# A feed-forward tile's transposes issued ahead of the preceding tile's second product, with the split rows in two places and VectorE's low parts ahead of its result

## The diff under test

Each engine's order of a step is changed, and what it needs with it. TensorE does the transposes of tile k - 2 behind the first product and the rows, and then the results of tile k - 3. ScalarE does the high parts of tile k - 2 at the end of its step, VectorE the low parts of tile k - 2 behind the mean of tile k and ahead of the result of tile k - 3; its centred rows stand ahead of the mean. The split rows alternate between two places by `t % 2`, and ScalarE waits for the second product of two tiles back (`o_mm`, which starts at 1 now). The transposes, high and low parts of tile 0 and the mean of tile 2 move into `drain`.

```diff
--- before.py
+++ after.py
@@ -163,7 +163,12 @@
             return qq[t % 4 // 2][:, :, :, :].rearrange("p h j e -> p (h j e)")[:, t % 2 * HID:(t % 2 + 1) * HID]
 
         f_xb = probs[:, 0, :, :, :].rearrange("p s j c -> p (s j c)").rearrange("p (t d) -> p t d", d=D)
-        ht_hi, ht_lo = (y[:, 0:2, :].rearrange("p j t -> p (j t)") for y in (y_hi, y_lo))
+        def ht_hi(t):
+            return y_hi[:, t % 2 * 2:t % 2 * 2 + 2, :].rearrange("p j t -> p (j t)")
+
+        def ht_lo(t):
+            return y_lo[:, t % 2 * 2:t % 2 * 2 + 2, :].rearrange("p j t -> p (j t)")
+
         f_out = pt[:, :, :].rearrange("p a (b d) -> p (a b) d", d=D)
 
         psum = ExitStack()
@@ -697,7 +702,9 @@
                 if active(n, t):
                     for h in range(2):
                         act.wait_ge(th_mm, n * 8 + (2 * t + h + 1))
-                        act.activation(ht_hi[:, 512 * h:512 * h + 512], ps_th[h][:, :], ACT.Copy).then_inc(th_hi, 1)
+                        if not isinstance(n, int) or t >= 2:
+                            act.wait_ge(o_mm, n * 4 + (1 + t - 1))
+                        act.activation(ht_hi(t)[:, 512 * h:512 * h + 512], ps_th[h][:, :], ACT.Copy).then_inc(th_hi, 1)
 
             def centre(n, t):
                 if active(n, t):
@@ -718,10 +725,10 @@
                     act.activation(hid(t), hid(t), ACT.Gelu, accum_out=h_sum[:, t % 4:t % 4 + 1]).then_inc(gelu_done, 1)
 
             def step(n, k):
-                transposed_hi(n, k - 3)
                 centre(n, k - 1)
                 rows_hi(n, k + 1)
                 gelu(n, k)
+                transposed_hi(n, k - 2)
 
             def drain():
 
@@ -740,6 +747,7 @@
                 centre(0, 1)
                 gelu(0, 2)
                 rows_hi(0, 3)
+                transposed_hi(0, 0)
 
             batch_ring(act, body, drain, lambda: weight_hi_part(3))
             tile_loop(act, step, 3)
@@ -751,7 +759,7 @@
 
             for i, (s, n) in enumerate((*((x, 1) for x in job_free), (score_free, 2), (exp_done, 2), (rec_ready, 1), (norm_done, 2),
                          (pt_mm, 3), (pt_done, 1), (y_mm, 2), (y_hi_done, 2), (y_free, 1),
-                         (tx_free, 1 + EARLY), (tx_mm, EARLY), (tx_hi, EARLY), (th_free, 2), (z_free, 2), (o_free, 1), (x_loaded, 16),
+                         (tx_free, 1 + EARLY), (tx_mm, EARLY), (tx_hi, EARLY), (th_free, 2), (z_free, 2), (o_free, 1), (o_mm, 1), (x_loaded, 16),
                          *((x, 16) for x in stored))):
                 dve.memset(gate[:, 8 + i:9 + i], 0.0).then_inc(s, n)
             dve.memset(kt[:, T:KPAD], 0.0)
@@ -1011,8 +1019,8 @@
                 if active(n, t):
                     for h in range(2):
                         dve.wait_ge(th_hi, n * 8 + (2 * t + h + 1))
-                        dve.tensor_tensor(ht_lo[:, 512 * h:512 * h + 512], ps_th[h][:, :],
-                                          ht_hi[:, 512 * h:512 * h + 512].bitcast(F32), ALU.subtract)\
+                        dve.tensor_tensor(ht_lo(t)[:, 512 * h:512 * h + 512], ps_th[h][:, :],
+                                          ht_hi(t)[:, 512 * h:512 * h + 512].bitcast(F32), ALU.subtract)\
                             .then_inc(th_free, 1)
 
             def hidden(n, t):
@@ -1036,7 +1044,7 @@
 
             def result(n, t):
                 if active(n, t):
-                    dve.wait_ge(o_mm, n * 4 + (t + 1))
+                    dve.wait_ge(o_mm, n * 4 + (1 + t + 1))
                     dve.wait_ge(scale2_ready, n * 4 + (t + 1))
                     dve.wait_ge(xb_ready, n * 4 + (t + 1))
                     dve.wait_ge(stored[t % 4], n * 16 + (16 + 16 * (t // 4)))
@@ -1052,13 +1060,13 @@
                                              in1=gain1[:, :], op0=ALU.subtract, op1=ALU.mult).then_inc(xm_ready, 1)
 
             def step(n, k):
-                mean(n, k - 1)
-                transposed_lo(n, k - 3)
                 hidden(n, k)
                 rows_lo(n, k + 1)
                 variance(n, k - 1)
+                centred_rows(n, k + 2)
+                mean(n, k)
+                transposed_lo(n, k - 2)
                 result(n, k - 3)
-                centred_rows(n, k + 2)
 
             def drain():
 
@@ -1083,6 +1091,8 @@
                 rows_lo(0, 3)
                 centred_rows(0, 4)
                 lo_part(DRAIN, AFTER, AFTER_JOBS[3])
+                mean(0, 2)
+                transposed_lo(0, 0)
 
             def last_moments():
                 for job in AFTER_JOBS:
@@ -1277,15 +1287,15 @@
                     pe.wait_ge(o_free, n * 4 + (t + 1))
                     for h in range(2):
                         pe.wait_ge(th_free, n * 8 + (2 + 2 * t + h + 1))
-                        last = ternary_matmul(ps_o[:, 0:D], [(ht_hi[:, i * P:(i + 1) * P], ht_lo[:, i * P:(i + 1) * P],
+                        last = ternary_matmul(ps_o[:, 0:D], [(ht_hi(t)[:, i * P:(i + 1) * P], ht_lo(t)[:, i * P:(i + 1) * P],
                                                               t2T[:, i, :]) for i in range(4 * h, 4 * h + 4)],
                                               first=h == 0, final=h == 1)
                     last.then_inc(o_mm, 1)
 
             def step(n, k):
-                transposed(n, k - 3)
                 hidden(n, k)
                 rows(n, k + 1)
+                transposed(n, k - 2)
                 results(n, k - 3)
 
             def drain():
@@ -1310,6 +1320,7 @@
                 rows(0, 3)
                 job_product(DRAIN, AFTER, AFTER_JOBS[3])
                 all_taken_out(pe)
+                transposed(0, 0)
 
             batch_ring(pe, body, drain)
             tile_loop(pe, step, 3)
```

## The program it belongs to

```python
def _L0_ffn_ref(x, ln1_g, ln1_b, w1, b1, ln2_g, ln2_b, w2, b2):
    h = layer_norm(x, ln1_g, ln1_b)
    h = jnp.einsum('bsd,hd->bsh', h, ternary_quant(w1)) + b1
    h = jax.nn.gelu(h, approximate=False)
    h = layer_norm(h, ln2_g, ln2_b)
    out = jnp.einsum('bsh,dh->bsd', h, ternary_quant(w2)) + b2
    return out
x = L0_attn_X
x = x + _L0_attn_ref(_layernorm(x, axis=-1), L0_attn_Wq, L0_attn_Wk, L0_attn_Wv, L0_attn_Wo)
x = x + _L0_ffn_ref(_layernorm(x, axis=-1), L0_ffn_ln1_g, L0_ffn_ln1_b, L0_ffn_w1, L0_ffn_b1, L0_ffn_ln2_g, L0_ffn_ln2_b, L0_ffn_w2, L0_ffn_b2)
```

## Baseline

| | |
|---|---|
| median of 3 | 659.59 us (659.17 to 660.31) |
| the profiled execution | 659.23 us, span 657.4 us |
| granted TensorE clock | 0.997 of full speed |
| busy in the whole span | TensorE 94%, ScalarE 76%, VectorE 72%, GpSimd 46% |
| second part, one tile | 4.86 us: first product 1.85, rows 0.22, results 1.92, transposes 0.87 |
| VectorE, one tile | product taken out 1.28, low rows 0.42, variance 0.21, result 0.48, centred rows 0.76, mean 0.14, low parts 1.27 |
| ScalarE, one tile | high parts 1.09, centre 1.15, squares 1.06, high rows 0.36, GELU 1.06 |
| GpSimd, one tile | multiply by the gain 2.41, residual with bias 0.74, power 0.74 |

### Its profile

The page is one execution under the profiler, slowest core; times in us unless marked ns, Lnnn a source line. Parts: engine busy times, 40 slices in busy tenths (PEclk is TensorE's granted clock), DMA queues, the critical chain, the costliest instruction groups (busy, mean ns, idle before and its releaser), DMA issues.

```text
span 657.4 us, 16799 instructions
## 1 busy us (share of the span) xinstructions
PE 617.6 (94%) x4860; PEld 521.8 (79%) x4860; DVE 472.1 (72%) x2315; ACT 502.3 (76%) x1610; POOL 305.4 (46%) x350
## 2 busy tenths in 40 slices
PE   1878999999999999999999999999998999999996
PEld 1656787888878878888887878878777999999995
DVE  5468778757766775776776687666657888888884
ACT  3276867877786787777779678668787999999994
POOL 1133335244343343334343342545336877878773
PEclk9998999999999999999999999999999999999999
DMA  7144201000000100100010010003000000000010
GB/s 200 36 125 167 80 7 46 8 5 27 22 0 15 38 0 5 33 16 4 17 33 0 5 37 12 6 19 105 2 1 8 25 31 24 24 32 24 24 34 32
DMA packets 23601, 21.87 MB, mean 33 GB/s; under 512 B 4928, under 2 KB 22800, under 8 KB 23568
## 3 DMA queue, kind: packets, MB, share of 16 engines
q1 hardware_dynamic: 21664, 18.85, 9.4%
q10 hardware_dynamic: 1904, 2.62, 1.4%
HBM read 10.23 MB, written 4.19 MB: 22 GB/s over the span
## 4 chain that ended last, share of the span: by engine, by line
PE 54%; ACT 21%; DVE 13%; issue 10%; DVEq 1%; DMA 1%; POOL 0%; ACTq 0%
ACT probs L645 15%; PE ps_job L1106 7%; PE ps_job L1108 6%; PE ps_job L1107 6%; PE ps_o L1241 5%; PE ps_o L1242 5%; PE ps_y L1155 4%; PE ps_z L1241 4%; PE ps_z L1242 4%; PE ps_th L1252 4%; PE ps_pt L1136 4%; PE ps_score L1125 4%; DVE xn L910 3%; ACT y_hi L667 2%; DVE probs L870 1%
## 5 line engine op out<-in xcount | busy, mean ns | idle before, releaser
L645 ACT ACTIVATE probs<-probs,neg_max 120x128 f32<-120x128 f32 (+3 forms) x544 | 207.0, 383 | 114.6 <-DVE neg_max L870 114.4
L547 POOL TENSOR_TENSOR probs<-probs,row_rec 120x512 f32<-120x512 f32 (+1 forms) x144 | 134.5, 955 | 279.0 <-DVE row_rec L881 279.0
L645 ACT ACTIVATION_READ_ACCUMULATOR probs<-probs,neg_max 120x1 f32 (+2 forms) x544 | 102.9, 189 | 0.0
L870 DVE CUSTOM_DVE_ANT_0 probs<-ps_score,mask_block 120x128 f32<-120x128 f32 (+1 forms) x416 | 92.5, 281 | 6.5 <-issue 6.3
L574 POOL TENSOR_TENSOR q<-w_raw,gain 128x1024 f32<-128x1024 f32 x32 | 77.3, 2414 | 38.9 <-ACT w_raw L705 38.9
L1155 PE MATMUL ps_y<-pt,v_all 128*64 128x240 f32 (+3 forms) x576 | 71.3, 368 | 12.0 <-ACT pt L657 5.8
L1106 PE MATMUL ps_job<-wo_hi,y_hi 128*128 128x256 f32 x256 | 78.2, 306 | 0.3 <-DVE x_all L847 0.3
L1125 PE MATMUL ps_score<-kb,q 64*120 64x128 f32 (+3 forms) x1088 | 77.6, 281 | 0.8 <-DVE neg_max L870 0.5
L1125 PEld LDWEIGHTS ps_score<-kb,q 64*120 64x120 f32 (+2 forms) x1088 | 64.3, 180 | 15.9 <-issue 9.7
L1108 PE MATMUL ps_job<-wo_hi,y_lo 128*128 128x256 f32 x256 | 72.3, 282 | 0.0
L1107 PE MATMUL ps_job<-wo_lo,y_hi 128*128 128x256 f32 x256 | 72.2, 282 | 0.0
(11 more groups left out here) (144 smaller groups left out, 1488.6 us busy)
## 6 DMA issues: line engine op xcount, KB each, us to landing
x_all<-in_L_attn_X_dram SPq DMA_DIRECT2D x8, 512.0 KB, 3.6
out_dram<-pt SPq DMA_DIRECT2D x32, 128.0 KB, 1.7
w_raw<-in_L_ffn_w_dram SPq DMA_DIRECT2D x2, 1024.0 KB, 5.9
v_all<-v_st SPq DMA_DIRECT2D x16, 112.0 KB
st_wq<-in_L_attn_Wq_dram ACTq DMA_DIRECT2D x1, 1024.0 KB, 8.3
st_wo<-in_L_attn_Wo_dram ACTq DMA_DIRECT2D x4, 256.0 KB, 10.5
v_all<-v_st SPq DMA_DIRECT2D x16, 64.0 KB
v_all<-v_all SPq DMA_DIRECT2D x56, 4.0 KB
```

Source lines behind the costliest of these rows:

```text
L547: pool.tensor_tensor(p, p, row_rec[0:un.rows, un.slot, 0:2 * un.groups].unsqueeze(2) .to_broadcast([un.rows, 2 * un.groups, un.keys]), ALU ...
L645: last = act.activation(p, p, ACT.Exp, scale=-1.0, bias=neg_max[0:un.rows, un.slot, 2 * r + g:2 * r + g + 1], accum_out=row_sum[0:un.rows, ...
L870: last = dve.tensor_tensor_reduce(probs[0:un.rows, u // 2 % 3, un.slot, group, 0:un.keys], ps_score[g][0:un.rows, col:col + un.keys], mask ...
```

## Forecast, written ahead of the run

The prediction took TensorE to bound the kernel's second part, at 4.86 us a tile. From 659.6 us it took 2.2 off at the far end and added 0.9 at the near end: 658.3 us, range 657.0 to 660.0.

## On the chip

About level: a run takes 0.23% less time than it did.

The kernel after takes 658.83 us (median of 12; 658.21 to 659.46). Twelve executions of the kernel before, taken over the same time, have a median of 659.96 us: seven lie between 659.17 and 660.31, five between 661.37 and 661.98. The ratio is 0.9977 with a 95% interval of 0.9966 to 0.9988; it follows the means (660.40 and 658.85 us), so the kernel after is faster by 0.23%. The forecast was 658.3 us. The size came out near it, but the trace shows that it was not made of the two terms that the forecast added.

The account below looks back on a forecast made before the run.

Parts of the forecast that it names:

- Far end: End of the second part: last transposes start at 647.4 us, last results at 650.2 instead of 652.40, 2.2 us less.
- Near end: Start of the second part: VectorE does tile 0's low parts before the last moments, so TensorE goes on 0.9 us later.
- Middle: Middle of the second part: same products in another order, TensorE busy throughout, so again 4.86 us a tile.
- The loop through product, GELU, high parts, low parts and result: Loop closed by the new order in the second part: durations together 4.7 us, just under TensorE's 4.86 a tile.
- The strongest way to the other side: Rival, steady tiles: centred rows beside GpSimd's multiply stretch the 4.7 us loop to 4.97, adding 3.1 us, 661.4; slower 0.13.

## Review

### Why the prediction came near and was wrong in its steps

**The main cause of the measured gain is none that was forecast.** In the kernel before VectorE stood for 3.38 us without a releaser, near 434 us, some 11 us behind the exit of the loop over the batches, and this cost 1.84 us of the kernel's time. The change adds one memset to VectorE's setup, and the wait is gone. One such memset alone, put into the kernel before, took it from 659.75 to 658.23 us (ratio 0.9968), with the wait gone; the full change with this memset on GpSimd took 662.08 us (ratio 1.0019), with the wait back. The prediction summed only the part whose order is changed and took the rest as equal. It came near by luck: 1.3 us less was forecast and 1.1 measured by the medians, but the same order without the memset on VectorE was slower than before, outside the forecast range of 657.0 to 660.0 us. That the place of VectorE's instructions decides is shown, by taking one away and by adding one; that the wait is a fetch of them is argued, since the profile names no releaser. The Trainium skill ("Runtime: NRT & Kernel Launch", section "Instruction fetch mechanics") says that instructions are streamed in blocks and that a taken branch out of what has been fetched ahead stalls the engine. The trace agrees in that the wait depends on the place of the instructions and comes behind a loop; it stands 28 instructions of VectorE behind the exit and not at the branch, and the trace shows nothing of the blocks themselves.

**The changed part itself got slower, where 1.3 us less was forecast.** From the last attention matmul to the last result it went from 154.45 to 155.44 us, by these terms:

- *Far end: 2.2 us less forecast, 1.37 measured (16.30 to 14.93 us from the last tile's first product to the last result).* The direction held: three waits for low parts went, 1.07 us each (the forecast gave them as 1.07 to 1.24). The step failed in taking the last transposes, started when GpSimd's last multiply is done, as the only limit. The second product's PSUM bank is single, so the last tile's product waits until VectorE has taken the preceding one out, a row of 0.58 us; with another bank for that one tile this end was 0.83 us shorter. The waits of the kernel before had hidden this one, since they came between the same two products.
- *Near end: 0.9 us more forecast, 1.48 measured for tiles 3 to 6 (14.60 to 16.08 us).* The order that was named is the cause: with VectorE's last moments ahead of tile 0's low parts again, the stretch takes 14.61 us. The forecast followed the delay to tile 4 (its wait of 0.79 us is there) and stopped; tile 5 started 5.34 us behind it, 0.48 more than the 4.86 of a free tile. Some 0.4 us of this are the transposes ahead of it, held for low parts; the waits of their weight loads from 505 to 513 us are `PEld ps_th L1262 <- DVE y_lo L1022: 0.4, 2, 0.2`. VectorE came to these low parts late, since a centring of 128x256 elements ahead of them took 1.65 us beside GpSimd's multiply (its rows stand further on). Between the last attention matmul and tile 3 0.28 us were won, which the forecast lacked.
- *Leaving the loop over tiles: nothing forecast, 1.31 us more measured (14.58 to 15.89 us for three tiles).* This is the largest miss in the changed part: the forecast looked at its two ends and took all between as steady. The last scales, 128x4 elements and 0.22 us in the kernel before, took 2.40 us, until the end of a multiply of GpSimd that had started 0.03 us earlier. The instruction stayed at its place behind the step, but the new step ends at another time of GpSimd's. Moved to where GpSimd has short instructions it took 0.54 us, and the three tiles 14.56. The Trainium skill ("SBUF — State Buffer", section "Who interferes with whom") states that VectorE and GpSimd share a pair of ports which, where VectorE's instruction is in a mode that uses both ports, the one that issues first holds for its whole instruction, while the other blocks; it names the tensor-scalar operation among those that can enter such a mode. The trace agrees for the 2.40 and the 0.54 us: both times VectorE's instruction ends within 0.03 us of GpSimd's. In the kernel before it does not: there the scales took 0.22 us inside a power of GpSimd on 128x1 elements (619.09 to 619.83 us), which did not hold them to its end.
- *Middle: 4.86 us a tile forecast, 4.85 measured.* TensorE is busy for 10.00 of 10.00 us in both. The loop through product, GELU, high parts, low parts and result fits, as forecast. With the moments ahead of the low parts again a tile takes 4.84 us; why is not shown.

**The strongest way to the other side was the wrong one.** The rival said that centred rows held up by GpSimd's multiply would make the loop through VectorE 4.97 us long and cost 3.1 us over 28 tiles. In the middle they took 0.75 us, as before. One of them took 1.65 us, at 506.51 us in the kernel after, beside a multiply that ended at 507.88:

```profile
505.49 2.39 POOL L579 TENSOR_TENSOR q<-w_raw,gain 128x1024 f32<-128x1024 f32 x1
...
506.51 1.65 DVE L1058 SCALAR_TENSOR_TENSOR f_xm<-x_all,f_mean,gain 128x256 f32<-128x256 f32 x1
```

The thought was sound but applied to the steady loop alone. Asked of every VectorE instruction at both ends of the loop, it could have found this row and the last scales.

**What the change is worth.** With the scales moved and the moments put back the changed part takes 152.31 us, 2.14 less than before: 1.37 at the far end and the rest mainly from 0.02 us a tile and the 0.28 us ahead of tile 3. The time was 655.98 us (ratio 0.9931), of which some 1.8 us belong to the memset's place.

### What to carry to other kernels

When a change in one part moves the time little, compare the traces from landmark to landmark over the whole kernel before believing the sum: here one added setup instruction gave 1.84 us behind a loop's exit and hid that the new order had cost 1.0. When an engine's order is changed, look up what GpSimd is doing at the new time of every VectorE instruction, the one-off ones around the loop too. And when a wait is taken away at the end of a pipeline, follow each buffer of the last tiles once more, since a single PSUM bank becomes the next limit.

### What the runs showed of the hardware

- VectorE's wait of 3.4 us, 28 instructions behind the exit of a loop, was there in the two kernels with the same number of its instructions ahead of it (3.38 and 3.40 us) and absent in all six with one more (0.8 us, for another engine's work). One memset whose value nothing reads was worth 0.3% here.
- Such a wait can cost more than itself. In the profiled execution of the kernel with the wait back, TensorE's granted clock fell to 0.50 between 442 and 444 us, and the stretch took 1.39 us more than in the kernel before. The two kernels with the wait have a second group of slower executions: of 21 of the kernel before, 13 took 659.22 to 660.08 us with a mean granted clock of 0.997 and 8 took 660.53 to 662.15 with 0.992 to 0.995; with the wait back it was 660.31 to 660.75 at 0.997 and 661.72 to 662.87 at 0.995. With the memset alone all nine lie between 657.59 and 658.79. That the clock falls behind the wait in the slower ones of the kernel before too is not shown, since none of them was profiled.
- A VectorE instruction on 128x4 elements took 2.40, 0.54 or 0.22 us by what GpSimd was doing, while those on 128x1 beside such multiplies kept to 0.20. The profile counts the blocked time as busy: no idle time and no releaser is shown for it.
